# 71 instead of 72 expert tiles per layer, and two-fold buffers numbered inside the layer

## The edit

`TILES` becomes (8192 + 8 * 127) // 128 = 71 in place of (8192 + 8 * 128) // 128 = 72. With an odd number of tiles in layer 0, `base + k` would begin layer 1 at the other parity than the buffers' users assume by `k` alone, so all two-fold buffers of a tile now go by `k`, its number in the layer. `FILL` is rounded up and the DRAM scratch is sized by it: `FILL` stays 9, and the scratch stays 112 tiles. `ROOTS` moves from 70 to 69 by its definition, the combine's steps (61 to 68) stay. The waits on four-fold buffers still go by the number over both layers, so that `base` in them is 71 in layer 1.

```diff
-TILES = (HALVES * SEQ * TOP + E * P) // P
+TILES = (HALVES * SEQ * TOP + E * (P - 1)) // P
...
-FILL = (TILES + SPARE - FILL_AT) // FILL_ROWS
+FILL = -(-(TILES + SPARE - FILL_AT) // FILL_ROWS)
...
-        slot_rows = [nc.dram_tensor(f"slot_rows{m}", ((TILES + SPARE) * P, RW), F32, kind="Internal").ap()
+        slot_rows = [nc.dram_tensor(f"slot_rows{m}", ((FILL_AT + FILL * FILL_ROWS) * P, RW), F32, kind="Internal").ap()
...
             def tile_rows(layer, n, k):
 
                 base = layer * TILES
-                k2 = (base + k) % 2
+                k2 = k % 2
...
             def tile(layer, n, k):
                 base = layer * TILES
-                k2 = (base + k) % 2
+                k2 = k % 2
                 k4 = (base + k + 1) % 4
```

## The program it belongs to

```python
x = x + 0.5 * ffn(layernorm(x))            # layer 0
x = x + attention(layernorm(x))            # chunks of 128 tokens, 16 heads, a state carried along
x = x + 0.5 * ffn(layernorm(x))            # layer 1, the same weights

def ffn(x):                                # 4096 tokens, 8 experts, two experts per token
    h = x + layer_norm(x) @ attn_w.T
    t = layer_norm(h)
    top_vals, top_idx = top_k(t @ gate_w.T, 2)
    share = softmax(top_vals)
    for e in range(8):                     # inner width 512
        out += share_of(e) * (silu(t @ gate_proj[e].T) * (t @ up_proj[e].T)) @ down_proj[e].T
    return h + out
```

## Baseline

| what | value |
|---|---|
| time before, median of 3 runs | 835.39 us (831.81 to 838.26) |
| profiled execution, its own time | 836.73 us |
| its span | 834.9 us, 19467 instructions |
| TensorE matmul busy | 706.3 us, 85% |
| VectorE busy | 556.7 us, 67% |
| ScalarE busy | 405.5 us, 49% |
| GpSimd busy | 303.3 us, 36% |
| gate and up matmuls, line 1598 | 2304 for 144 tiles, 276 ns each |
| down matmuls, line 1613 | 1152 for 144 tiles |
| TensorE's granted clock, mean | 0.973 |

### Its profile

How to read it: one execution, slowest core, us unless ns; L and a number is a source line. 1 busy time by engine, 2 the same in 40 slices (tenths; PEclk the granted TensorE clock), 3 DMA queues, 4 the chain that set the end, 5 groups by cost and what they waited for, 6 DMA issues and landing times.

```text
span 834.9 us, 19467 instructions
## 1 busy us (share of the span) xinstructions
PE 706.3 (85%) x5804; PEld 613.1 (73%) x5805; DVE 556.7 (67%) x1731; ACT 405.5 (49%) x859; POOL 303.3 (36%) x340
## 2 busy tenths in 40 slices
PE   1631799989999977999989897689889989999990
PEld 1521799989999975666657665456689989999990
DVE  2667479485333767888899999989685483333554
ACT  3651585643333333646557685267346643333330
POOL 2054633767633347100000000572037527733330
PEclk9999999999999998999999999799999999999995
DMA  9914575778877943000000000014257768877975
GB/s 312 384 51 124 157 221 172 225 233 250 267 241 235 296 135 101 1 2 0 1 1 1 1 2 1 33 52 126 69 184 232 240 189 244 254 244 234 292 240 157
DMA packets 120675, 129.47 MB, mean 155 GB/s; under 512 B 33552, under 2 KB 76688, under 8 KB 120464
## 3 DMA queue, kind: packets, MB, share of 16 engines
q1 hardware_dynamic: 102576, 105.19, 41.6%
q0 software_dynamic: 8704, 17.97, 5.9%
q10 hardware_dynamic: 9312, 5.30, 2.1%
HBM read 98.77 MB, written 29.64 MB: 154 GB/s over the span
## 4 chain that ended last, share of the span: by engine, by line
PE 50%; DVE 24%; issue 11%; ACT 7%; POOL 4%; DMA 3%; ACTq 0%; SPq 0%; DVEq 0%; POOLq 0%
PE bank L1598 20%; PE bank L1613 11%; PE bank L1631 7%; DVE shared L1328 4%; POOL y_rows L588 4%; PE bank L1664 2%; DVE mix L1398 2%; PE bank L1522 2%; PE bank L1508 2%; DVE yroot L1335 2%; PE bank L1586 1%; PE bank L1722 1%; ACT rx L838 1%; DMA Y<-y_rows 1%; PE bank L1516 1%
## 5 line engine op out<-in xcount | busy, mean ns | idle before, releaser
L1598 PE MATMUL bank<-xsT,wst 128*128 128x128 f32 x2304 | 282.5, 276 | 0.0
L1598 PEld LDWEIGHTS bank<-xsT,wst 128*128 128x128 f32 x2304 | 270.5, 193 | 0.0
L588 POOL DMA_INDIRECT y_rows<-ys,back x144 | 140.7, 977 | 194.2 <-DVE ys L1231 172.8
L1217 DVE TENSOR_TENSOR shared<-shared,bank 128x512 f32<-128x512 f32 x144 | 98.8, 686 | 145.1 <-PE bank L1598 127.4
L1613 PE MATMUL bank<-wd,shared 128*128 x1152 | 153.5, 276 | 10.3 <-DVE ys L1231 10.0
L735 ACT ACTIVATE xsT<-bank,cols 128x128 f32<-128x128 f32 x144 | 65.7, 456 | 173.0 <-PE bank L1586 173.0
L1613 PEld LDWEIGHTS bank<-wd,shared 128*128 128x128 f32 x1152 | 140.1, 192 | 12.8 <-issue 12.8
L572 POOL DMA_INDIRECT slot_rows<-n,slot x128 | 127.8, 999 | 40.4 <-issue 30.5
L1631 PE MATMUL bank<-rx,kz 128*128 128x512 f32 x256 | 124.3, 609 | 1.0 <-ACT rx L838 1.0
L742 ACT ACTIVATE shared<-bank 128x512 f32<-128x512 f32 x144 | 85.9, 597 | 54.1 <-PE bank L1598 52.7
L558 POOL COPY n<-ids 128x4 int32<-128x4 int32 (+1 forms) x28 | 5.7, 204 | 273.0 <-DVE slot L1121 211.1
(11 more groups left out here) (186 smaller groups left out, 936.8 us busy)
## 6 DMA issues: line engine op xcount, KB each, us to landing
wst<-in_wg SPq DMA_DIRECT2D x144, 256.0 KB
wst<-in_wu SPq DMA_DIRECT2D x144, 256.0 KB
slot_rows<-Y SPq DMA_DIRECT2D x18, 520.0 KB, 9.7
xs<-slot_rows SPq DMA_DIRECT2D x144, 64.0 KB
Y<-y_rows ACTq DMA_DIRECT2D x16, 256.0 KB
Y<-y_rows SPq DMA_DIRECT2D x16, 256.0 KB
back<-slot_rows SPq DMA_DIRECT2D x144, 1.0 KB
y_rows<-ys,back POOLq DMA_INDIRECT x144
```

The lines of the kernel that those rows point to most:

```text
L588: pool.indirect_dma_start(y_rows, bass.IndirectOffsetOnAxis(back[:, n, 1:2].bitcast(I32), 0), ys[:, n % RING, :], None).then_inc(s_back[(b ...
L1217: dve.tensor_tensor(hidT[:, k2, :], sg[:, k2, :], bank[3 + k2][:], ALU.mult).then_inc(s_hid, 1)
L1598: mm = pe.matmul(bank[1 + 2 * m + k2][:, c * P:(c + 1) * P], wst[:, w4, m, c * P:(c + 1) * P], xsT[:, k2, :], start=True, stop=True)
```

## On the chip

About level: a run takes 0.48% less time than it did.

The changed kernel takes 831.28 us (median of 13 runs, 828.92 to 834.44) against 835.39 us for the kernel before, also over 13 runs: a ratio of 0.9952, with a 95% interval of 0.9933 to 0.9971, so 4.0 us less (2.4 to 5.6). The profiled execution took 831.44 us, its span is 829.6 us against 834.9.

What follows compares the result with a forecast made beforehand. The prediction took TensorE's matmuls to set the pace where the change acts, at 2.79 us a tile. One tile less per layer gave 2 x 2.79 = 5.6 us, so 835.4 - 5.6 = 829.8 us, between 826.0 and 833.5.

Steps and rivals of the forecast that it cites:

- two tiles less, each worth what its matmuls take: Near each layer's end: one tile out, worth 2.79 us (1.79 gate and up, 0.89 down, 0.11 transpose); 5.6 us in all.
- Both ends of a layer are on the path: Attention starts when layer 0's last tile is copied; readback, adds and stores wait for layer 1's last scatter.
- only move earlier: At the layers' ends: the pipeline's drain and the readback stay as they are and shift earlier; no cost in the sum.
- The forecast delay of the table switch: Before the attention's roots: the table switch moves one tile earlier, costing at most some tenths of a microsecond; left out.
- The strongest way to the other side: Layer 1: new weight buffer order makes TensorE wait 0.15 us a tile over 71 tiles, 10.7 us; kernel about 840 us.

## Afterwards

### Why the prediction was right, and what its sum left out

**The main cause, as forecast: two tiles less, each worth what its matmuls take.** The prediction read 2.79 us from one tile's gate and up matmuls to the next and took two of them off. The time moved from 835.39 to 831.28 us, a ratio of 0.9952 (0.9933 to 0.9971), inside the forecast range of 826.0 to 833.5 and to the side that was forecast. That alone says little, since the range was mostly scatter and no change at all would have missed it by only 1.9 us; the traces show the mechanism. Two tiles' matmuls are gone, and the others still take 2.79 us a tile. Cut at the same instructions in the traces of all runs but the one with 70 tiles, layer 0 took 220.4 to 224.3 us in four traces with 72 tiles and 218.7 to 220.2 us in five with 71, on average 2.7 us less; layer 1 took 208.4 to 210.4 us and 205.7 to 206.4 us, on average 3.1 us less. With 70 tiles in each layer in place of 72 they took 215.5 and 202.9 us, and the time fell by 9.8 us (7.2 to 12.3).

**Both ends of a layer are on the path, as forecast.** Shortening layer 0 alone gave a ratio of 0.9976 (0.9948 to 1.0005), layer 1 alone 0.9953 (0.9934 to 0.9972), 2.0 and 3.9 us. For layer 0 the time alone does not exclude zero. The trace supports it: with that layer alone shortened the attention's first transposes came at 306.9 us, against 310.6 us in the kernel before and 309.4 us with layer 1 alone shortened. The stretch behind layer 1's last tile stayed at 23.3 us against 23.4.

**The step that was mis-sized: "only move earlier".** The forecast let the attention begin 2.79 us earlier and otherwise run as it did, so its sum has no term for what a shift costs there. The sum was 829.8 us, 1.5 us under the measured median. The interval of the measured gain, 2.4 to 5.6 us, just reaches the forecast 5.6, so it is the traces that show a loss. From the attention's first transposes to its first output projection it took 43.2 us with 72 tiles in layer 0 (43.3 in a second trace), 43.2 with 70, and with 71 tiles 45.4 and 44.9 us in two traces of the changed kernel and 44.5 us with layer 0 alone shortened. The loss has three parts:

- In all three traces with 71 tiles ScalarE's first copy in the attention comes 0.3 us later.
- In the second and the third of them the rest, 1.4 and 0.9 us, is VectorE, which normalizes and mixes rows while GpSimd adds layer 0's output to the other sequence. The second pair of normalizations took 1.35 us before, 2.48 and 2.58 us there; the four mix behind it 2.94 us before, 5.15 and 4.71 us there.
- In the first of them the pair was as long (2.40 us) but hidden: beside it the score matmuls, TensorE's next work, took 5.55 us instead of 3.70, since they began while the granted clock was 0.50, and these 1.85 us with the 0.3 us are the 2.2 us of that trace.

With GpSimd's additions left out of both kernels, the stretch took 41.0 and 41.4 us, and the pair 0.59 us in each. So the additions cost 2.2 us of this stretch before the change, and 3.1 and 3.5 us in the two traces with 71 tiles in which the clock did not hide it; without them only 0.4 us of the loss is left.

One normalization took 1422 ns at the longest in the changed kernel and 526 ns with the additions left out, at the same median (340 and 341 ns); one mix 1484 and 488 ns. The Trainium skill (SBUF — State Buffer, section "Who interferes with whom") says that a VectorE instruction in one of its two-port modes and a GpSimd instruction compete for one pair of SBUF ports, which the one that issues first holds for its whole length while the other waits. The trace agrees with such a wait: the pair of normalizations ended 0.08 us behind the end of a GpSimd addition. It does not show in which mode they ran. The collision could have been looked for before the prediction, for in the kernel before GpSimd was busy for 22.03 of the 43.2 us.

**What is still open.** Whether the odd number of tiles itself brings the collision. Behind the attention's first transposes the second pair of normalizations began after 9.9 to 10.1 us in the three traces with 71 tiles in layer 0, and after 9.3 us in three with 72 or 70. Of this 0.3 us are ScalarE's later copy (in the chain of waits 0.35 us of issue ahead of it instead of 0.05; why was not tried). The other 0.4 to 0.5 us are four matmuls just ahead, of 0.71 us with 72 and 70 tiles and 1.07 to 1.23 us with 71: the low clock ended 7.5 to 8.2 us behind the first transposes with 72 and 70 tiles, and 9.3 us or more behind them with 71. So the clock may bear on the loss by when its low stretch ends. Whether that time follows the change or the single execution is not shown by three traces of each; with the additions left out of the changed kernel it ended early, after 7.0 us, although layer 0 had 71 tiles. GpSimd's first addition of a loaded row block also came 1.6 us earlier behind the first transposes than with 72 tiles (5.7 us instead of 7.3), but with 70 tiles it did so too (5.8 us), without the loss.

**The forecast delay of the table switch, left out of the sum: right.** ScalarE must load another function table before it takes the roots for the attention's normalization, and this moved one tile earlier, close behind the last statistics. The load starts at 300.37 us and ends at 301.65, the roots follow at 301.67, and the variances were ready at 300.70: no wait at all.

**The strongest way to the other side, new order of the four weight buffers at 0.15 us a tile: did not come.** In the changed kernel layer 1 began at tile number 71 and its tiles took 205.7 us, as with layer 1 alone shortened, where it began at 72; 0.15 us a tile would have been 10.7 us. A wait of a single tile of 0.6 to 1.1 us stands near the end of layer 1 in four of the five traces in which it begins at 71, and in none of the five in which it begins at 72 or 70 (0.2 us at most). Layer 0 has such waits in either kernel, so whether the odd beginning costs some half a microsecond, a part of the missing 1.5, is not shown.

### What to carry to other kernels

Where one engine is busy for the whole of a stretch, a unit of its work taken out is worth its period in the chain of waits. Traces cut at the same instructions show where a gain or a loss lies, but one trace is not enough: a layer with the same number of tiles differed by up to 4 us from trace to trace, and only the mean over several came near the period. Behind the stretch "everything moves earlier" is an assumption: look for engines that run beside each other at the seam, here GpSimd's additions beside VectorE's normalizations, since a shift of some tenths decides who waits for whom. A loss that one trace shows in two places needs a second trace of the same kernel before either is called the cause: in the first trace here the slow matmuls had hidden the collision.

### What the runs showed of the hardware

The second pair of VectorE normalizations of 128x128 took 0.59 us with GpSimd's additions left out, and 0.88 to 2.58 us beside them; the four mix of 128x256 behind it took 1.67 us and 2.92 to 5.15 us. Leaving those additions out of the kernel before was worth 2.6 us by itself (ratio 0.9969, 0.9949 to 0.9990), and 2.2 us of it show in the attention's first stretch (43.2 to 41.0 us), where the chain of waits does not pass through GpSimd. The low clock at the attention's start (0.50) lasted 6.8 us in seven traces and 13.7 us in one of the two of the changed kernel, with the same program.
